# Queries of two heads in the rows of one product, with transfers that spread them for the scores

**Trace summary.** One profiled execution on the slowest core, in us unless ns is written; L12 is line 12 of the kernel. 1 busy time (PEld: TensorE's weight loads), 2 busy tenths in 40 slices (PEclk: granted clock), 3 DMA queues, 4 the chain that ended last, 5 costly groups with the idle time before them and its releaser, 6 DMA issues.

```text
span 1208.5 us, 31674 instructions
## 1 busy us (share of the span) xinstructions
PE 1068.9 (88%) x9760; PEld 746.7 (62%) x9760; DVE 958.5 (79%) x2725; ACT 654.2 (54%) x1450; POOL 622.6 (52%) x1004
## 2 busy tenths in 40 slices
PE   1758899999999999999999869899999999999992
PEld 1636677777777777777777635466666666666661
DVE  5759999999999999999999829966666666666662
ACT  0247777777777777777777743344444444444440
POOL 1437776666666666676666533333333333333331
PEclk9979999999999999999999969999999999999996
DMA  6211222222112222222211000000000000000000
GB/s 216 90 40 42 61 62 59 59 59 59 59 59 59 59 60 62 58 66 61 62 63 56 16 1 0 1 3 17 17 16 13 15 17 17 16 13 15 17 17 17
DMA packets 42626, 51.35 MB, mean 42 GB/s; under 512 B 12544, under 2 KB 33760, under 8 KB 42336
## 3 DMA queue, kind: packets, MB, share of 16 engines
q1 hardware_dynamic: 42592, 50.92, 14.0%
HBM read 44.21 MB, written 6.24 MB: 42 GB/s over the span
## 4 chain that ended last, share of the span: by engine, by line
PE 70%; DVE 15%; issue 7%; ACT 3%; DMA 1%; POOL 1%; SPq 0%; DVEq 0%; ACTq 0%; POOLq 0%
PE tok_b L900 12%; PE q_bank L900 9%; PE max_b L900 8%; PE pool_b L900 8%; PE s_bank L900 8%; PE lat_b_ L900 7%; PE turn_b L900 6%; PE ctx_b L990 4%; DVE row_max L700 3%; PE ctx_b L900 3%; ACT q_a L439 2%; PE turn_b L1002 2%; DVE res L817 1%; DVE q_b L675 1%; DVE th L689 1%
## 5 line engine op out<-in xcount | busy, mean ns | idle before, releaser
L419 POOL TENSOR_TENSOR q_b<-q_b,q_a 128x508 f16<-128x508 f32 x144 | 165.7, 1151 | 301.3 <-ACT q_a L548 301.3
L548 ACT ACTIVATE q_a<-q_b 128x508 f16<-128x508 f32 x144 | 90.2, 627 | 194.4 <-DVE q_b L805 192.9
L700 DVE TENSOR_REDUCE row_max<-max_b 127x4 f32<-127x508 f32 x192 | 130.2, 678 | 9.4 <-PE max_b L900 5.1
L459 ACT ACTIVATE probs<-s_bank,exp_scale 127x508 f32<-127x508 f32 x192 | 129.7, 675 | 6.1 <-PE s_bank L900 6.1
L900 PE MATMUL max_b<-lat_a,q_a 128*127 128x127 f16 x768 | 80.9, 228 | 56.0 <-ACT q_a L439 55.3
L675 DVE TENSOR_TENSOR q_b<-q_bank,q_a 64x508 f16<-64x508 f32 x192 | 128.4, 669 | 2.3 <-ACT q_a L439 2.3
L900 PE MATMUL tok_b<-w_tok_s,xT 96*128 96x192 f32 (+1 forms) x512 | 115.5, 352 | 15.7 <-DMA xT<-in_x_t 15.7
L900 PEld LDWEIGHTS max_b<-lat_a,q_a 128*127 128x127 f16 x768 | 67.9, 139 | 88.3 <-ACT q_a L439 76.0
L664 DVE TENSOR_SCALAR xn<-res,mv,rstd 127x192 f32 (+1 forms) x128 | 103.6, 810 | 14.5 <-POOL rstd L339 14.4
L439 ACT ACTIVATE q_a<-q_bank 128x508 f16<-128x508 f32 x192 | 111.4, 580 | 4.1 <-PE q_bank L900 3.8
L900 PE MATMUL q_bank<-lat_a,head_hi 128*128 128x127 f16 x768 | 109.8, 223 | 1.2 <-DVE q_b L675 0.5
(11 more groups left out here) (178 smaller groups left out, 3062.9 us busy)
## 6 DMA issues: line engine op xcount, KB each, us to landing
wins<-in_x SPq DMA_DIRECT2D x64, 384.0 KB, 3.6
xT<-in_x_t SPq DMA_DIRECT2D x64, 192.0 KB, 3.2
out<-res SPq DMA_DIRECT2D x16, 381.0 KB
z2T<-in_w SPq DMA_DIRECT2D x2, 1728.0 KB, 9.1
score<-score SPq DMA_DIRECT2D x64, 1.0 KB
q_b<-max_hlT SPq DMA_DIRECT2D x64, 6.0 KB
z2T<-in_w SPq DMA_DIRECT2D x1, 864.0 KB, 6.1
stage<-in_head_res SPq DMA_DIRECT2D x1, 768.0 KB, 4.9
```

Of the source, the lines that this page charges most:

```text
L419: pool.tensor_tensor(inner_lo[:, half_, :], inner[:, half_, :], inner_hi[:, half_, :], ALU.subtract).then_inc(s["inner_lo_done"], 1)
L459: act.activation(probs[:, (side + u) % 2, :], s_bank[0:P, 0:UW], ACT.Exp, scale=exp_scale[0:P, :]).then_inc(s["exp_done"], 1)
L548: act.activation(inner_hi[:, half_, :], inner[:, half_, :], ACT.Copy).then_inc(s["inner_hi_done"], 1)
L700: dve.tensor_reduce(row_max[:, side, u * U:(u + 1) * U], max_bank[0:P, 0:UW].rearrange("p (h m) -> p h m", h=U), AX.X, ALU.max).then_inc(s ...
```

**Old kernel.**

| | before |
|---|---|
| time, median of 3 runs | 1208.31 us (1207.73 to 1209.07) |
| the profiled execution's own time, and its span | 1210.33 us, 1208.5 us |
| busy share of the span: TensorE, VectorE, ScalarE, GpSimd | 88%, 79%, 54%, 52% |
| busy in 300 to 376 us (76 us of the steps): TensorE, VectorE, ScalarE, GpSimd | 70.54, 70.49, 53.89, 51.65 us |
| busy in 700 to 1208 us (508 us): TensorE, VectorE | 469.65, 336.15 us |
| share of the DMA engines' time used in 300 to 376 us | 21.2% |
| starts of the chain's `max_b` piece that opens a step | 329.77, (a loop turn), 349.91, 359.80, 369.67 us |
| DMA, issue to landing: `wins` (384 KB), `xT` (192 KB) | 3.6 us, 3.2 us |

**Reference program.**

```python
h = _L0_tok_ref(x, ...)                                # windows pooled with softmax weights: 64 x 127 x 192
# attention of layernorm(h), 12 heads, rank 64
latent    = einsum('bnh,rh->bnr', hidden, basis_w)
centered  = head_residual - mean(head_residual, axis=0)
head_mats = core / 12 + centered                       # 12 x 64 x 64
scores    = einsum('bnr,hrs,bms->bhnm', latent, head_mats, latent) / sqrt(64)
probs     = softmax(scores, axis=-1)
ctx       = einsum('bhnm,bhmd->bhnd', probs, v)        # v = hidden @ value_w.T + value_b, 16 wide per head
h = h + ctx
h = h + ffn(layernorm(h))                              # 8 routed experts and a shared one
```

**Change tried.** The query product takes weights in which two different heads fill the 128 columns, so that one product of a pair gives the queries of head `2k` or so in rows 0 to 63 and of its partner in rows 64 to 127: six pairs instead of twelve heads (`NP = 6`, `QW = 6 * P` columns). ScalarE copies the high part of a group's pairs to `q_pair`, VectorE writes the remainder to `q_b`, both now 128 x 254 instead of 508 columns. The maxima's product takes `q_pair` and `lat_d`, a latent of 2P columns that is block-diagonal (rows 0 to 63 in its first P columns, rows 64 to 127 in the others). For the scores, whose operands keep their layout, four transfers copy the two halves of `q_pair` into both halves of the rows of `q_a`, one moves the lower rows of `q_b` to columns of their own, and one makes `lat_b` from `lat_a`. The maxima's rows are brought in after the remainder's transfer has landed, since they overwrite rows that it reads. All 71 steps are written out.

```diff
-def walk(eng, step):
-    for it in range(HEAD):
-        step(it, it % 2)
-    with eng.Fori(HEAD // UNROLL, TAIL // UNROLL) as turn:
-        for m in range(UNROLL):
-            step(UNROLL * turn + m, m % 2)
-    for it in range(TAIL, LAST):
+def walk(step):
+    for it in range(LAST):
         step(it, it % 2)
...
-        head_hi = sb("head_hi", [128, NH, 128], F16)
+        head_hi = sb("head_hi", [128, NP, 128], F16)
...
+        lat_d = sb("lat_d", [128, 2, 2 * P], F16)
+        q_pair = sb("q_pair", [128, 2, QW], F16)
...
# SyncE, between the load of xT and the maxima's rows
+                if on(j + 1):
+                    sp.wait_ge(s["lat_hi"], j + 2)
+                    sp.dma_start(lat_b[0:R, par, :], lat_a[0:R, par, :]).then_inc(s["lat_b_in"], 16)
                 if on(j):
+                    side = 1 - par
+                    sp.wait_ge(s["q_hi"], NU * (j + 1))
+                    for r in (0, R):
+                        for c in (0, 1):
+                            sp.dma_start(q_a[r:r + R, side, c * QW:(c + 1) * QW],
+                                         q_pair[c * R:(c + 1) * R, side, :]).then_inc(s["q_hi_in"], 16)
+                    sp.wait_ge(s["q_lo"], NU * (j + 1))
+                    sp.dma_start(q_b[0:R, side, QW:2 * QW], q_b[R:128, side, 0:QW]).then_inc(s["q_lo_in"], 16)
+                if on(j):
                     sp.wait_ge(s["maxT_copied"], j + 1)
+                    sp.wait_ge(s["q_lo_in"], 16 * (j + 1))
                     sp.dma_start(q_b[R:R + 2, 1 - par, :].rearrange("r (h n) -> r h n", h=NH),
                                  max_hlT[:, 1 - par, :]).then_inc(s["max_rows_in"], 16)
...
# ScalarE
-                    act.activation(q_a[:, side, u * UW:(u + 1) * UW], q_bank[:, 0:UW],
+                    act.activation(q_pair[:, side, u * 2 * P:(u + 1) * 2 * P], q_bank[:, 0:2 * P],
                                    ACT.Copy).then_inc(s["q_hi"], 1)
...
-                    act.activation(lat_a[:, par, :], lat_bank[:, 0:P], ACT.Copy).then_inc(s["lat_hi"], 1)
-                    act.activation(lat_b[0:R, par, :], lat_bank[0:R, 0:P], ACT.Copy).then_inc(s["lat_b_done"], 1)
+                    act.activation(lat_d[R:128, par, P:2 * P], lat_bank[R:128, 0:P], ACT.Copy)
+                    act.activation(lat_a[0:R, par, :], lat_bank[0:R, 0:P], ACT.Copy)
+                    act.activation(lat_d[0:R, par, 0:P], lat_bank[0:R, 0:P], ACT.Copy).then_inc(s["lat_hi"], 1)
...
# VectorE
-                    dve.tensor_tensor(q_b[0:R, side, u * UW:(u + 1) * UW], q_bank[0:R, 0:UW],
-                                      q_a[0:R, side, u * UW:(u + 1) * UW], ALU.subtract).then_inc(s["q_lo"], 1)
+                    cols = slice(u * 2 * P, (u + 1) * 2 * P)
+                    dve.tensor_tensor(q_b[:, side, cols], q_bank[:, 0:2 * P], q_pair[:, side, cols],
+                                      ALU.subtract).then_inc(s["q_lo"], 1)
...
# TensorE
-                    for h in range(U):
-                        o = q_bank[:, h * P:(h + 1) * P]
-                        mm(o, head_hi[:, u * U + h, :], lat_a[:, side, :], stop=False)
-                        last = mm(o, head_lo[:, u * U + h, :], lat_a[:, side, :], start=False)
+                    for k in range(2):
+                        o = q_bank[:, k * P:(k + 1) * P]
+                        mm(o, head_hi[:, 2 * u + k, :], lat_a[:, side, :], stop=False)
+                        last = mm(o, head_lo[:, 2 * u + k, :], lat_a[:, side, :], start=False)
...
-                    for h in range(U):
-                        c = (u * U + h) * P
-                        last = mm(max_bank[0:P, h * P:(h + 1) * P], q_a[:, side, c:c + P], lat_a[:, side, :])
+                    for k in range(2):
+                        c = (2 * u + k) * P
+                        last = mm(max_bank[0:P, k * 2 * P:(k + 1) * 2 * P], q_pair[:, side, c:c + P], lat_d[:, side, :])
...
                         pe.wait_ge(s["max_rows_in"], 16 * (n + 1))
-                        pe.wait_ge(s["lat_b_done"], n + 1)
-                        pe.wait_ge(s["q_lo"], NU * (n + 1))
+                        pe.wait_ge(s["lat_b_in"], 16 * (n + 1))
+                        pe.wait_ge(s["q_hi_in"], 16 * 4 * (n + 1))
```

More of the change, by code:

```diff
@@ L51 @@
 UW = U * P
+NP = NH // 2
+QW = NP * P
 E, TOPK, G = 8, 2, 4
@@ L60 @@
 KT = D // 2
-HEAD, TAIL = 12, B
-UNROLL = 4
 HEADS_MADE, ATTN_SPLIT, HEADS_SPLIT = 0, 2, 3
@@ L136, in audio_tower @@
         w2_lo = sb("w2_lo", [128, NE, D], F16)
-        head_hi = sb("head_hi", [128, NH, 128], F16)
-        head_lo = sb("head_lo", [128, NH, 128], F16)
+        head_hi = sb("head_hi", [128, NP, 128], F16)
+        head_lo = sb("head_lo", [128, NP, 128], F16)
         stage = sb("stage", [128, 64 * 53])
         gate_raw = sb("gate_raw", [128, 3, E])
-        head_raw = stage[:, 0:NH * 128].rearrange("p (h s) -> p h s", h=NH)
-        core_raw = stage[:, NH * 128:NH * 128 + 128]
+        head_raw = stage[:, 0:NH * R].rearrange("p (h s) -> p h s", h=NH)
+        core_raw = stage[:, NH * 128:NH * 128 + R]
         b_tok_s = stage[:, NH * 128 + 256:NH * 128 + 256 + D]
-        head_sum = stage[:, NH * 128 + 128:NH * 128 + 256]
+        head_sum = stage[:, NH * 128 + 128:NH * 128 + 128 + R]
         NSC = 7
@@ L239, in audio_tower @@
             "ffn_hi", "ffn_lo",
-            "xT_in0", "xT_in1", "wins_in0", "wins_in1", "max_rows_in", "shifted_in",
+            "xT_in0", "xT_in1", "wins_in0", "wins_in1", "max_rows_in", "shifted_in", "lat_b_in", "q_hi_in", "q_lo_in",
             "tok_psum", "pooledT_psum", "h_psum", "z1T_psum", "lat_psum",
@@ L252, in audio_tower @@
             "val_done", "q_lo", "max_done", "maxT_copied", "recip_done", "att_done", "logits_copied",
-            "vpe1", "rstd1", "z1_hi", "z1_done", "vpe2", "rstd2", "z2_hi", "z2_done", "lat_b_done",
+            "vpe1", "rstd1", "z1_hi", "z1_done", "vpe2", "rstd2", "z2_hi", "z2_done",
             "prod_done", "half_done", "pooled_done", "neg_done", "max_hi", "max_hl_done", "res_done",
@@ L309, in step @@
                     sp.dma_start(w2_raw, w2).then_inc(s["w2_params"], 16)
-            walk(sp, step)
+            walk(step)
             with sp.Fori(0, NG) as g:
@@ L325, in _ @@
                     (q_b[R:128, :, :], 0.0), (lat_b[R:128, :, :], 0.0), (lat_b[R:R + 2, :, :], SHIFT),
-                    (eps[:], 1e-5), (minus_half[:], -0.5), (zero[:], 0.0), (unshift[:], -1.0 / SHIFT))):
+                    (eps[:], 1e-5), (minus_half[:], -0.5), (lat_d[:], 0.0), (zero[:], 0.0), (unshift[:], -1.0 / SHIFT))):
                 pool.memset(place, value).then_inc(s["consts"], 1)
@@ L401, in step @@
                                               bass.bass_isa.ReduceOp.absmax).then_inc(s["amax_done"], 1)
-            walk(pool, step)
+            walk(step)
             started = 0
@@ L527, in step @@
                                        scale=inverse[:, c:c + 1]).then_inc(s["ffn_hi"], 1)
-            walk(act, step)
+            walk(step)
             act.wait_ge(s["logits_copied"], B)
@@ L596, in make_heads @@
                 link(dve.tensor_scalar(core_raw, core_raw, 1.0 / NH, None, ALU.mult))
-                link(dve.tensor_tensor(head_raw, head_raw, core_raw.unsqueeze(1).to_broadcast([128, NH, 128]),
+                link(dve.tensor_tensor(head_raw, head_raw, core_raw.unsqueeze(1).to_broadcast([128, NH, R]),
                                        ALU.add))
@@ L618, in split_heads @@
             def split_heads():
-                split(head_hi[:], head_lo[:], head_raw, head_raw, head_hi[:], HEADS)
+                pair_raw = head_raw.rearrange("p (q a) s -> p q (a s)", a=2)
+                split(head_hi[:], head_lo[:], pair_raw, pair_raw, head_hi[:], HEADS)
                 link(dve.tensor_tensor(exp_scale[:], power[:, BASIS:BASIS + 1], power[:, BASIS:BASIS + 1], ALU.mult))
@@ L699, in maxima @@
                         dve.wait_ge(s["neg_done"], n - 1)
-                    dve.tensor_reduce(row_max[:, side, u * U:(u + 1) * U],
-                                      max_bank[0:P, 0:UW].rearrange("p (h m) -> p h m", h=U),
+                    dve.tensor_reduce(row_max[:, side, :].rearrange("p (a q) -> p q a", a=2)[:, 2 * u:2 * u + 2, :],
+                                      max_bank[0:P, 0:UW].rearrange("p (q a m) -> p q a m", q=2, a=2),
                                       AX.X, ALU.max).then_inc(s["max_done"], 1)
@@ L706, in step @@
                 if on(n4):
-                    dve.wait_ge(s["lat_b_done"], n4 + 1)
-                    dve.tensor_tensor(lat_a[R:128, par, :], lat_bank[R:128, 0:P], lat_a[R:128, par, :],
+                    dve.wait_ge(s["lat_hi"], n4 + 1)
+                    dve.tensor_tensor(lat_a[R:128, par, :], lat_bank[R:128, 0:P], lat_d[R:128, par, P:2 * P],
                                       ALU.subtract).then_inc(s["lat_lo"], 1)
@@ L796, in step @@
                     split_lo(LO_SPLITS[it])
-            walk(dve, step)
+            walk(step)
```

(10 more changed lines are left out.)

**Predicted.** A serial path on the one DMA queue was to bound each step at 12.2 us instead of 9.89: some 58 steps gain 2.3 us, six about 1.2 us, less about 9 us, +131 us: 1338 us, range 1260 to 1400.

**After the run.** Slower: a run takes 20.2% more time than it did.

The changed kernel takes 1452.45 us (median of four runs, 1445.47 to 1457.86) against 1208.02 us before: a ratio of 1.2018 (95% interval 1.1962 to 1.2075), 20% slower.

The account below looks back on a forecast made before the run.

Parts of the forecast that it names:

- this path and its order: SyncE's one DMA queue: latent copies, issues, remainder's landing, then maxima's landing, before the next score product; step 12.2 us.
- Issues: On the one DMA queue, five issues at 0.62 us bring the remainder's transfer to 8.0 us.
- Landings: Behind the issues, two landings one after the other, remainder then maxima's rows, each at an estimated 2.1 us.
- the start of the path: The queue starts when the latent copies are done, about 4.9 us after the step's first score product; 5.56 us before the change.
- TensorE would now wait about 3 us in each step: TensorE in the stage of steps: waits about 3 us per step, in which the saved products vanish.
- the 12.2 us predicted: Length of a step in the changed kernel, from one first score product to the next; 9.89 us before.
- Six slower early steps: Six early steps of the stage, already slower, grow by about 1.2 us, where some 58 others gain 2.3 us.
- Written-out steps: Writing out the loop drops some 0.4 us at each of 13 loop turns, about 5 us in all.
- The savings alone: TensorE's step: fewer query products and a shorter query copy would alone bring it to about 8.9 us.
- the forecast of 131 us: Whole kernel: longer steps, less about 9 us for loop turns and smaller head setup, give +131 us.
- The way to the other side: Issues at 0.35 us and landings at 1.5 us give steps of 9.6 us or less, about 1180 us; faster 0.10.

**Why the prediction was right in kind and too small in size.**

**The cause.** The six added transfers put a serial path on SyncE's one queue, and the step became as long as that path: latent copies, five issues, the landing of the query remainder, the landing of the maxima's rows, the next score product. With all of the change but these transfers (made for two of 64 batches only) the kernel took 1176.65 us; with them 1452.45 us, so they cost 276 us, what they do to the clock included. The saved products and copies are worth about 20 us: the kernel before with its steps written out took 1196.87 us. Issuing one of them, the copy of the latent, behind the other five instead of ahead of them brought 1285.40 us; taking the remainder's landing off the path brought 1400.23 us. The prediction named this path and its order, and that holds.

**Issues: right.** Five issues at 0.62 us, 3.1 us, were priced from a transfer of the same queue before; they take 3.11 us in one step followed through the chain of waits, 3.20 on average.

**Landings: about right.** Two landings were put at 2.1 us each; from issue to what they release they took 2.23 and 2.14 us, the first 2.31 on average, together some 0.25 us more per step than the 4.2 us put down. The Trainium skill, "DMA: Bandwidth & Descriptors", section "Anatomy of one DMA", gives a fixed cost of about 2.0 us, most of it completion and not bytes, for transfers issued by GpSimd. For those of SyncE's queue the trace comes near it: 2.10 us for 6 KB, 1.8 us for 16 KB, 2.16 us for 95 KB. How much of that is completion no run here shows.

**The step that failed: the start of the path.** The prediction said that the latent copies end about 4.9 us after the step's first score product. It was 5.99 us in that step and 6.25 us on average (8.39 us from the issue of the maxima's rows to that of `lat_b`, less 2.14 us of landing). The 4.9 us came from durations of the kernel before, in which TensorE hardly waited and was granted its full clock. The prediction itself said that TensorE would now wait about 3 us in each step, and did not ask what the wait does to the clock. The granted clock fell from 1.00 to 0.84 in the stage, a mixture of the two levels, 2.4 and 1.2 GHz: TensorE waited about 4 us in each step, and in each of the 54 steps between 120 and 880 us the granted clock was 0.73 to 0.88, so that part of the products after the wait ran at half speed (four query products 0.42 instead of 0.22 us, two score products 0.85 instead of 0.43 us). With the wait filled by products of no use the clock was 1.00, the same stretch took 4.51 us, a step without late landings took 12.00 us, and the kernel took 1385.27 us: 67 us less for more work. That 12.00 us comes so close to the 12.2 us predicted is in part luck: at the full clock the start is 0.4 us shorter than put down, and the transfers are 0.2 us longer. The Trainium skill, "TensorE: Matmul & The Clock Gate", Part 1, says that throttled is the default state and that activity releases it. The trace agrees: 0.84 with the wait idle, 1.00 with it filled.

**Smaller terms.** Six slower early steps were to grow by 1.2 us each; they grew by 3.1 on average (96.45 us instead of 77.97), since the new path sets them too: 11 us more. Written-out steps were to save 5 us; alone, in the kernel before, they saved some 12 us. The savings alone were to bring a step to 8.9 us, which was too much: without the transfers it is 9.45 us, against 9.71 us for the kernel before written out, and the chain of waits then runs through VectorE.

**The sum.** Of the 104 us by which the profiled spans (235 us apart) exceed the forecast of 131 us, the start of the path gives about 77 us (1.35 us on 57 steps), the early steps 11 us, landings and issues about 20 us (0.35 us on 57 steps); the last step, 9.90 us instead of some 13.9, takes 4 us off. The other terms cancel within a few us. The way to the other side, 1180 us, asked for issues of 0.35 us and landings of 1.5 us; they were 0.60 and 2.1 us. That the kernel without the transfers took 1176.65 us says nothing for it.

**What to carry to other kernels.**

A transfer that replaces a copy is not free, even where the DMA engines have room (31% of their time was used here): each took 0.5 to 0.6 us of the issuing queue and about 2 us to land, and what waits for a second transfer behind the first adds the two. Before adding one, follow the queue in its fixed order from the last operand that it waits for to the product that needs the result, and compare with the step; the order of issue alone (the copy of the latent behind the five other transfers instead of ahead of them) was worth 167 us. And when a change makes TensorE wait in every step, don't price its products by durations measured when it did not: here the stretch of products that opens a step took 4.5 us at the full clock and 6.0 us at the clock that the waits left.

**What the hardware showed that was not expected.**

- Products of no use can pay: 14 float32 products in each step's wait made the kernel 67 us faster (1452.45 to 1385.27 us), at a granted clock of 1.00 instead of 0.84.
- Where a fetch of instructions fell into the window of a 95 KB transfer, issue to next issue took up to 4.01 us; in the 20 steps without one it was 2.22 to 2.24 us (the kernel with the filled wait). The coincidence was seen, not isolated, and in the changed kernel two of six such windows took 2.23 us. With the loop back the instruction packets between 160 and 600 us fell from 47 to 6 and the time by 13 us, loop turns included.
- Writing 52 looped steps out gained some 12 us in the kernel before, 0.16 us in most steps and not only at the loop's turns (9.87 to 9.71 us).
